# Layer 1's scores as 64-row tiles into two banks by turns, with narrower key spreads and a new stage order

### What does this kernel compute?

```python
x = rms_norm(hidden_states, ln_in_w)
mixed = jnp.where(vm, x @ v_qkv, x @ l_qkv)
q, k, v = jnp.split(mixed, 3, axis=-1)                 # 16 heads of 16
q, k = apply_rotary(q, k, position_ids, l)
ctx = sdpa(q, k, v, causal=True)
hidden_states = residual + jnp.where(vm, ctx @ v_dense, ctx @ l_dense)
ci = rms_norm(hidden_states, ln_post_cross_w)
cq = heads(ci @ cq_w, NH, CHD)                         # 16 heads of 8
ck, cv = jnp.split(encoder_outputs @ ckv_w, 2, axis=-1)
cctx = sdpa(cq, ck, cv, causal=False)
hidden_states = hidden_states + cctx @ cdense_w
mi = rms_norm(hidden_states, ln_post_attn_w)
v_out = jax.nn.silu(mi @ v_gate) * (mi @ v_up) @ v_down
l_out = jax.nn.silu(mi @ l_gate) * (mi @ l_up) @ l_down
hidden_states = hidden_states + jnp.where(vm, v_out, l_out)
```

### Which lines change?

The keys of self attention are spread four-fold instead of eight-fold: the mask tells only which of 4 heads a partition has within its half of 64 partitions. The cross keys, which were spread twice (8 heads each for c = 0 and c = 1), are spread once, with 8 masks within each half. The scores are then formed by tiles of 64 rows: partitions 0 to 63 give scores into one bank and 64 to 127 into another, and the two are issued by turns. Bank i therefore holds the heads of partition half i, so the attention-value matmuls are indexed anew; their result for both halves goes into one bank ("pv") and is copied by one ScalarE instruction. The cross spread has a place of its own in K1 and no longer waits for the self scores. The lists of stages of all four engines and the bank uses are written anew, in all layers.

```diff
-        K1 = tiles("k1", [P, NC, NB, NH // NC, S])
+        K1 = tiles("k1", [P, 2, NC * NB * 4, S])
+        K_self = [t[:, 0].rearrange("p (c b h) s -> p c b h s", c=NC, b=NB) for t in K1]
+        K_cross = [t[:, 1].rearrange("p (b h) s -> p b h s", b=NB) for t in K1]

-    c[:, C_HS:C_HS + PR] = r[:, None] // HD1 == np.arange(PR)
-    c[:, C_HC:C_HC + NH] = r[:, None] // HDC == np.arange(NH)
+    c[:, C_HS:C_HS + 4] = r[:, None] % 64 // HD1 == np.arange(4)
+    c[:, C_HC:C_HC + 8] = r[:, None] % 64 // HDC == np.arange(8)

-        def spread_keys(eng, g, c, src, own):
-            shape = [P, NB, NH // NC, S]
+        def spread_keys(eng, to, src, own, n):
+            shape = [P, NB, n, S]
             keys = src.rearrange("p (b s) -> p b s", b=NB).unsqueeze(2).broadcast_to(shape)
-            return eng.tensor_tensor(K1[g][:, c], keys, own.unsqueeze(1).unsqueeze(3).broadcast_to(shape), ALU.mult)
+            return eng.tensor_tensor(to, keys, own.unsqueeze(1).unsqueeze(3).broadcast_to(shape), ALU.mult)

         def spread_self(eng, g, c):
-            return spread_keys(eng, g, c, KT[g][:, c, :], cst[:, C_HS:C_HS + NH // NC])
+            return spread_keys(eng, K_self[g][:, c], KT[g][:, c, :], cst[:, C_HS:C_HS + 4], 4)
-        def spread_cross(eng, g, c):
-            return spread_keys(eng, g, c, KcT[g][:], cst[:, C_HC + c * NH // NC:C_HC + (c + 1) * NH // NC])
+        def spread_cross(eng, g):
+            return spread_keys(eng, K_cross[g], KcT[g][:], cst[:, C_HC:C_HC + 8], 8)

-            def l1_s(g, c):
-                ps, done = fill(pe, f"s{c}", g)
+            def l1_s(g):
+                to = [fill(pe, f"s{i}", g) for i in range(2)]
                 read(pe, "qT", g)
-                pe.wait_ge(s1[g][f"k{c}"], 1)
-                nc.tensor.matmul(heads(ps[:]), bf_masks[:, C_I2T:C_I2T + P],
-                                 bf_masks[:, C_CAUSAL:C_CAUSAL + S].unsqueeze(1).broadcast_to([P, NH // NC, S]),
-                                 start=True, stop=False)
-                for b in range(NB):
-                    last = nc.tensor.matmul(ps[of_sequence(b), :], qT[g][:, c, of_sequence(b)],
-                                            K1[g][:, c, b].rearrange("p h s -> p (h s)"), start=False, stop=True)
-                last.then_inc(done, 1)
+                pe.wait_ge(s1[g]["k0"], 1)
+                pe.wait_ge(s1[g]["k1"], 1)
+                for ps, _ in to:
+                    nc.tensor.matmul(heads(ps[:]), bf_masks[:, C_I2T:C_I2T + P],
+                                     bf_masks[:, C_CAUSAL:C_CAUSAL + S].unsqueeze(1).broadcast_to([P, NH // NC, S]),
+                                     start=True, stop=False)
+                for c in range(NC):
+                    for b in range(NB):
+                        last = [nc.tensor.matmul(to[i][0][of_sequence(b), c * 4 * S:(c + 1) * 4 * S], qT[g][half(i), c, of_sequence(b)],
+                                                 K_self[g][half(i), c, b].rearrange("p h s -> p (h s)"), start=False, stop=c == NC - 1)
+                                for i in range(2)]
+                for i in range(2):
+                    last[i].then_inc(to[i][1], 1)

-            def l1_pv(g, c):
-
-                ps, done = fill(pe, f"pv{c}", g)
+            def l1_pv(g, i):
+
+                ps, done = part_of("pv", g, i, 2)
                 read(pe, "v", g)
-                read(pe, f"t{c}", g)
+                read(pe, f"t{i}", g)
...
             def l1_dense(g, c):
                 ps, done = part_of("dense", g, c, NC)
                 pe.wait_ge(s_w1[2], 16)
-                read(pe, f"pv{c}", g)
+                read(pe, "pv", g)
...
-            def l1_cs(g, c):
-                ps, done = fill(pe, f"c{c}", g)
-                pe.wait_ge(s1[g][f"k{c}"], 2)
+            def l1_cs(g):
+                to = [fill(pe, f"c{i}", g) for i in range(2)]
+                pe.wait_ge(s1[g]["kc"], 1)
                 read(pe, "cq", g)
                 for b in range(NB):
-                    last = nc.tensor.matmul(ps[of_sequence(b), :], qT[g][:, 0, of_sequence(b)],
-                                            K1[g][:, c, b].rearrange("p h s -> p (h s)"), start=True, stop=True)
-                last.then_inc(done, 1)
+                    last = [nc.tensor.matmul(to[i][0][of_sequence(b), :], qT[g][half(i), 0, of_sequence(b)],
+                                             K_cross[g][half(i), b].rearrange("p h s -> p (h s)"), start=True, stop=True)
+                            for i in range(2)]
+                for i in range(2):
+                    last[i].then_inc(to[i][1], 1)
```

The stage lists, for instance a stretch of TensorE's in layer 2:

```diff
             m_q(2, 1, 0)
-            m_k(3, 0, 0)
             m_q(2, 1, 1)
+            m_s(2, 1, 0)
             m_pT(2, 0, 0)
-            m_s(2, 1, 0)
+            m_k(3, 1, 1)
             m_pT(2, 0, 1)
             m_s(2, 1, 1)
             m_pv(2, 0, 0)
             m_pv(2, 0, 1)
-            m_v(3, 0, 0)
+            m_v(3, 1, 1)
             m_pT(2, 1, 0)
             m_wo(2, 0, 0)
+            m_wo(2, 0, 1)
+            m_v(3, 0, 0)
             m_pT(2, 1, 1)
-            m_wo(2, 0, 1)
             m_pv(2, 1, 0)
             m_pv(2, 1, 1)
```

More of the change, by code:

```diff
@@ L226, in build_program @@
         xn_of = [t[:].rearrange("p (n d) -> p n d", n=2) for t in PT[0]]
-        flat = [t[:].rearrange("p c b h s -> p (c b h s)") for t in K1]
+        flat = [t[:].rearrange("p w h s -> p (w h s)") for t in K1]
+        K_self = [t[:, 0].rearrange("p (c b h) s -> p c b h s", c=NC, b=NB) for t in K1]
+        K_cross = [t[:, 1].rearrange("p (b h) s -> p b h s", b=NB) for t in K1]
         Q = [t[:, 0:PR * P].rearrange("p (r t) -> p r t", r=PR) for t in flat]
@@ L704, in _ @@
             l0_scores(0)
-            l0_scores(1)
             l0_gate_x(0)
             l0_probs(0)
-            l1_ckv(1)
+            l0_scores(1)
             l0_read(0)
             setup_rope(0)
+            l1_ckv(1)
+            l0_gate(0)
             l0_probs(1)
-            l0_gate(0)
-            l0_read(1)
-            m_k(2, 1, 0)
             setup_shares(0)
             l0_gate_x(1)
+            l0_read(1)
+            m_k(2, 1, 1)
             l0_gate(1)
-            m_v(2, 1, 1)
+            m_k(2, 1, 0)
+            m_v(2, 0, 1)
+            l1_xT(0)
             m_k(2, 0, 0)
-            m_k(2, 1, 1)
-            l1_xT(0)
-            l1_ckv(0)
             l1_qk(0, 0)
             l1_qk(0, 1)
-            l1_v(0)
             l1_qT(0, 0)
             l1_xT(1)
+            l1_v(0)
+            m_v(2, 1, 1)
             l1_qT(0, 1)
-            m_v(2, 1, 0)
[L730 to L736, removed]
+            l1_qk(1, 0)
+            l1_s(0)
+            l1_v(1)
+            m_v(2, 0, 0)
+            l1_qk(1, 1)
+            m_v(2, 1, 0)
+            l1_pT(0, 0)
             l1_qT(1, 0)
-            l1_pT(0, 0)
             l1_pT(0, 1)
-            l1_qT(1, 1)
             l1_pv(0, 0)
             l1_pv(0, 1)
+            l1_qT(1, 1)
+            l1_ckv(0)
             l1_dense(0, 0)
             l1_dense(0, 1)
-            l1_s(1, 0)
-            l1_s(1, 1)
+            l1_s(1)
             l1_x2T(0)
             l1_cq(0)
-            m_v(2, 0, 1)
             l1_pT(1, 0)
-            l1_cs(0, 0)
-            l1_cs(0, 1)
+            l1_cs(0)
             l1_pT(1, 1)
@@ L755, in _ @@
             l1_pv(1, 1)
+            m_k(2, 0, 1)
             l1_dense(1, 0)
@@ L761, in _ @@
             l1_cpv(0, 1)
+            l1_cd(0)
             l1_x2T(1)
-            l1_cd(0)
+            m_k(3, 0, 0)
             l1_cq(1)
-            l1_cs(1, 0)
             l1_x3T(0)
-            l1_cs(1, 1)
+            l1_cs(1)
             l1_gu(0, 0)
-            l1_cpT(1, 0)
             l1_gu(0, 1)
             l1_cpT(1, 1)
+            l1_cpT(1, 0)
+            l1_cpv(1, 1)
             l1_cpv(1, 0)
-            l1_cpv(1, 1)
             l1_cd(1)
@@ L800, in _ @@
             m_pv(2, 0, 1)
-            m_v(3, 0, 0)
+            m_v(3, 1, 1)
             m_pT(2, 1, 0)
             m_wo(2, 0, 0)
+            m_wo(2, 0, 1)
+            m_v(3, 0, 0)
             m_pT(2, 1, 1)
-            m_wo(2, 0, 1)
             m_pv(2, 1, 0)
             m_pv(2, 1, 1)
-            m_k(3, 1, 1)
+            m_x2T(2, 0)
+            m_v(3, 1, 0)
             m_wo(2, 1, 0)
-            m_x2T(2, 0)
+            m_w1(2, 0, 0)
             m_wo(2, 1, 1)
-            m_v(3, 1, 1)
             m_w1(2, 0, 1)
             m_v(3, 0, 1)
+            m_k(3, 1, 0)
             m_x2T(2, 1)
-            m_w1(2, 0, 0)
-            m_k(3, 0, 1)
-            m_w1(2, 1, 0)
             m_w2(2, 0, 0)
             m_w2(2, 0, 1)
+            m_w1(2, 1, 0)
             m_w1(2, 1, 1)
+            m_k(3, 0, 1)
+            m_xT(3, 0)
             m_w2(2, 1, 0)
-            m_xT(3, 0)
-            m_k(3, 1, 0)
             m_w2(2, 1, 1)
@@ L833, in _ @@
             m_s(3, 1, 0)
+            m_s(3, 1, 1)
             m_pT(3, 0, 0)
-            m_v(3, 1, 0)
+            m_pT(3, 0, 1)
```

(280 more changed lines are left out.)

32 lines of the change are left out of this document (16 added, 16 removed), and 48 rows, old and new, of the table BANK_USES.

### Where does the old version spend its time?

The page is one execution under the profiler, slowest core; times in us unless marked ns, Lnnn a source line. Parts: engine busy times, 40 slices in busy tenths (PEclk is TensorE's granted clock), DMA queues, the critical chain, the costliest instruction groups (busy, mean ns, idle before and its releaser), DMA issues.

```text
span 184.5 us, 4598 instructions; the slowest of 8 cores (182.0 to 184.5 us)
## 1 busy us (share of the span) xinstructions
PE 161.2 (87%) x1780; PEld 125.1 (68%) x1780; DVE 121.0 (66%) x269; ACT 120.4 (65%) x358; POOL 93.7 (51%) x92
## 2 busy tenths in 40 slices
PE   0899989899858766969999999999999999978893
PEld 0687876367224333948796787789799986967792
DVE  0062368998889818776779695757647687567631
ACT  2245778578779877746460369969886598973440
POOL 8910368496995898977793143546305300042000
PEclk9999999999999999999999999999999999999999
DMA  5999999999900180000048400000000000000001
GB/s 90 293 333 322 334 338 357 318 343 334 299 24 0 43 306 0 4 0 0 4 124 281 169 4 0 4 0 5 0 4 0 4 0 4 0 4 0 4 0 57
DMA packets 4196, 20.30 MB, mean 110 GB/s; under 512 B 592, under 2 KB 1488, under 8 KB 2512
## 3 DMA queue, kind: packets, MB, share of 16 engines
q1 hardware_dynamic: 4176, 20.02, 33.4%
HBM read 19.75 MB, written 0.26 MB: 109 GB/s over the span
## 4 chain that ended last, share of the span: by engine, by line
PE 60%; DVE 14%; ACT 10%; issue 6%; POOL 5%; DMA 2%; SPq 0%; POOLq 0%; ACTq 0%
PE bank_C L373 16%; PE bank_A L373 11%; PE bank_D L373 10%; PE bank_B L373 10%; ACT e L946 5%; POOL wA L1636 3%; PE bank_A L650 2%; DMA cst<-in_constants 2%; DVE e L1351 2%; DVE mx L1333 2%; DVE k L323 2%; POOL wB L1636 1%; PE bank_A L502 1%; DVE mx L1336 1%; PE bank_C L502 1%
## 5 line engine op out<-in xcount | busy, mean ns | idle before, releaser
L1636 POOL TENSOR_TENSOR wA<-wA 128x512 f16<-128x512 f32 x34 | 40.9, 1214 | 37.8 <-ACT wA L862 31.5
L1636 POOL TENSOR_TENSOR wB<-wB 128x512 f16<-128x512 f32 x16 | 19.6, 1231 | 9.9 <-ACT wB L862 9.8
L1600 POOL TENSOR_TENSOR stats<-stats,neghalf 128x1 f32<-128x1 f32 x16 | 9.1, 569 | 12.8 <-DVE stats L1226 12.0
L1351 DVE TENSOR_TENSOR e<-e,mx 128x512 f32<-128x512 f32 x16 | 12.5, 784 | 0.5
L862 ACT ACTIVATE wB<-wB 128x512 f16<-128x512 f32 x16 | 10.1, 636 | 3.6 <-POOL wB L1636 3.6
L373 PE MATMUL bank_A<-wB,at 128*128 128x256 f16 x96 | 11.6, 272 | 0.0
L1410 DVE CAST wA<-wA 128x512 f16<-128x512 f32 x18 | 10.1, 585 | 1.5 <-POOL wA L1636 1.5
L946 ACT ACTIVATE e<-bank_A,mx 128x64 f32<-128x64 f32 x32 | 9.5, 329 | 1.5 <-DVE mx L1336 1.5
L862 ACT ACTIVATE wA<-wA 128x512 f16<-128x512 f32 x16 | 10.1, 637 | 0.5 <-POOL wA L1636 0.4
L373 PEld LDWEIGHTS bank_A<-wB,at 128*128 128x128 f16 x96 | 9.2, 98 | 1.3 <-issue 0.4
L1605 POOL TENSOR_SCALAR stats<-stats 128x1 f32<-128x1 f32 x8 | 2.5, 307 | 14.5 <-ACT pT L878 14.4
(11 more groups left out here) (335 smaller groups left out, 460.1 us busy)
## 6 DMA issues: line engine op xcount, KB each, us to landing
wB<-in_w SPq DMA_DIRECT2D x5, 1024.0 KB, 31.8
wA<-in_w SPq DMA_DIRECT2D x5, 1024.0 KB, 16.9
wA<-in_w SPq DMA_DIRECT2D x2, 1536.0 KB, 11.4
wA<-in_w SPq DMA_DIRECT2D x1, 1792.0 KB, 27.3
wA<-in_w SPq DMA_DIRECT2D x2, 512.0 KB, 9.0
w<-in_w_gate SPq DMA_DIRECT2D x1, 512.0 KB, 6.4
wB<-in_w SPq DMA_DIRECT2D x1, 512.0 KB, 7.6
w<-in_w SPq DMA_DIRECT2D x1, 512.0 KB, 9.7
```

What stands on the lines that cost most here:

```text
L1351: nc.vector.tensor_tensor(heads(e[c][g][:]), heads(e[c][g][:]), mx[c][g][:, 0, :].unsqueeze(2).broadcast_to([P, NH // NC, S]), ALU.mult).t ...
L1600: nc.gpsimd.tensor_tensor(stats[g][:, 9:10], stats[g][:, 8:9], neghalf[:], ALU.pow).then_inc(sems["r"], 1)
L1636: nc.gpsimd.tensor_tensor(lo, loaded_chunk(n, i), hi, ALU.subtract).then_inc(s_split[n], 1)
```

### What were the times without the change?

| | before |
|---|---|
| time, median of 3 runs | 185.0 us (184.86 to 185.09) |
| the profiled execution | 186.35 us |
| its span, slowest core (8 cores: 182.0 to 184.5) | 184.5 us |
| PE busy | 161.2 us (87%) |
| PE weight loads | 125.1 us (68%) |
| DVE busy | 121.0 us (66%) |
| ACT busy | 120.4 us (65%) |
| POOL busy | 93.7 us (51%) |
| granted TensorE clock, mean | 1.000 |

### Did it help?

Change in run time: +0.86%.

| | before | after |
|---|---|---|
| time, median of 15 runs beside each other | 185.17 us | 186.82 us |
| ratio after to before | | 1.0086, interval 1.0063 to 1.0109 |
| span of the profiled execution, slowest core | 184.5 us | 185.8 us |
| span of the median core, over the timed runs | 182.7 us | 182.4 us |
| cores with a span above 184 us | 5% | 23% (26 of 112) |

The change makes the kernel 0.9% slower. The median core became 0.3 us faster; it is the slowest core, which sets the time, that became slower. (The figures of the cores before come from the runs beside the first experiments; beside the later ones only 1% were above 184 us.) Every ratio and every figure of the cores here leaves out executions that were more than 1.5% above the fastest of their kernel, or in which one die was slower as a whole.

What follows compares the result with a forecast made beforehand. From 30 to 83 us no single engine is full; after that TensorE is busy 98%. 185.0 - 4.0 - 0.9 - 0.5 + 0.5 = 180.1, given as 180.9 us because some is lost to VectorE; range 177.8 to 184.4.

Steps and rivals of the forecast that it cites:

- The step of the prediction that failed: Score matmuls: four quadrants overlap, a pair costs about 1.0 us instead of 2.0; four pairs save 4.0 us ahead of 83 us.
- The weight loads: Score matmuls: 64 ns per instruction of the media scores (1.09 us for 16) says weight loads don't forbid the overlap.
- The self spread: Ahead of the first scores: halving takes about 1.4 us off 2.97 us; only the 0.9 us TensorE wait comes back.
- The cross spreads: Two of 2.0 us become one, freeing GpSimd of 4 us and more for feed-forward weight splits; 0.5 us gained.
- The single attention-value bank: In attention, the dense matmul must wait for both halves: 0.5 us lost.
- Layers 2 and 3: The new order there was put at nothing, since TensorE is full there.
- The forecast's other side: Row halves don't overlap, scores stay 2.0 us a pair, TensorE waits 2 to 3 us in layers 2 or 3: 186.5 us; slower 0.10.

Runs made afterwards that it cites:

- the first experiments: Follow-ups beginning with the changed kernel plus 18 extra bf16 products in three TensorE idle waits around 46 to 55 us; that one measured 1.0027 of the kernel before.

### Why was the prediction wrong?

The forecast was 180.9 us; the kernel went from 185.2 to 186.8 us, ratio 1.0086 (1.0063 to 1.0109).

**The main cause of the slowdown** is TensorE's clock, lost in two places. With extra matmuls that hold it in both, the changed kernel took 0.9990 (0.9972 to 1.0008) of the kernel before; held only in the middle 1.0027, only at the start 1.0032. Each is worth 0.5 to 0.6% by these ratios (0.3 to 0.4% by the medians), and together they are the whole loss; the intervals of the single ones (0.9990 to 1.0064 and 0.9993 to 1.0070) overlap, so their shares are rough. The clock explains why the kernel became slower. It doesn't explain why the forecast gain stayed away: with the clock held in both places the time was level with before and not 4 us below. The kernel before, helped at the start in the same way, did not gain (1.0037).

- *In the middle.* Scores that took 2.0 us of TensorE take 1.0 us, but the next work, the transposes behind the second norm, comes when VectorE, ScalarE and GpSimd are done with the residual and the norm. Its distance from the dense matmul ahead is the same before and after (5.2 and 5.1 us). The saved microsecond became idle time: that wait is 1.77 us where it was 0.37 to 0.46 us, with 0.81 us (as before) and 1.05 us following, and the media value matmul of 1.0 us that used to stand between them had been moved away. On all eight cores the granted clock then fell from 1.00 (2.4 GHz) to 0.50 (1.2 GHz) for 3.4 or 6.8 us. With that matmul left in its place, in a kernel with the new score tiles in the old order, the clock fell behind the scores on three of eight cores only. The cost is 0.5 to 0.7 us on the cores with the long fall (157.9 and 158.1 us from layer 1's first transposes to the end, 157.4 us with the clock held, for the cores that come late from the start). The Trainium skill, page "TensorE: Matmul & The Clock Gate", Part 1, describes such a gate, where the throttled state is the default and activity releases it; the trace agrees with the direction: the clock fell where TensorE had idled, and stayed at 1.00 where extra matmuls filled the waits.
- *At the start.* The new layer 0 order has cores that still run at half speed 9 us after their first matmul (a group of four gate matmuls takes 2.08 instead of 1.13 us) and reach layer 1 after 18.2 to 18.5 us, the others after 15.7 to 16.8 us: 8 of 32 cores, against 1 of 24 with the old order. With eight cores, nearly every run has such a core (in 14 of 15 executions a core was above 184 us), and the slowest sets the time. The old order, put back alone, removed them, but cost the others 1 us, and the kernel stayed at 1.0075.

**The step of the prediction that failed** is that 4.0 us less of TensorE work would come off the time. The size was right: a pair of score tiles fell from 2.0 to 1.0 us, so the quadrants overlap as foretold. That it lay on the path was wrong. Before, the first bank of a pair was full after 1.0 us and VectorE's maximum, the first step of the softmax, started on it; after, both banks are formed by turns and are full after 1.0 us. The first bank, which VectorE waits for, comes no sooner. The second comes 1 us sooner, and VectorE isn't free to read it. VectorE in the kernel before, on a core where the scores began at 48.66 us:

```profile
49.78 0.69 DVE L1333 TENSOR_REDUCE mx<-bank_D 128x8 f32<-128x512 f32 x1
50.51 0.69 DVE L1338 TENSOR_TENSOR e<-bank_D,mx 128x512 f32<-128x512 f32 x1
51.12 0.69 DVE L1333 TENSOR_REDUCE mx<-bank_A 128x8 f32<-128x512 f32 x1
```

and in the changed kernel with the clock held by extra matmuls in the middle, where they began at 48.68 us:

```profile
49.83 0.69 DVE L1350 TENSOR_REDUCE mx<-bank_B 128x8 f32<-128x512 f32 x1
50.55 0.69 DVE L1355 TENSOR_TENSOR e<-bank_B,mx 128x512 f32<-128x512 f32 x1
51.16 0.68 DVE L1350 TENSOR_REDUCE mx<-bank_B 128x8 f32<-128x512 f32 x1
```

The two agree within 0.05 us in every line: the softmax is where it was. The cleanest case is the kernel with the new tiles in the old order, which took 1.0097 of the kernel before. On its cores with the clock at 1.00, VectorE's first maximum came 1.13 to 1.15 us after the start of the scores in three of the four pairs, where it had come 1.12 to 1.14 us after it; in the fourth, the first tile's self scores, it came after 1.54 us where it had come after 1.76 us on seven of eight cores. The Trainium skill, page "TensorEngine Tiling (Array Packing)", section "PSUM Bottleneck", has the rule: tiling speeds up TensorE but not the evacuation of PSUM, the memory of these banks. This case agrees: about 1.0 us saved in a pair, and 0.0 us behind it in three of four. (The weight loads were foretold not to forbid the overlap, rightly; the figure read for it was off, as 1.09 us for 16 media scores is 68 ns each and not 64.)

**The self spread.** Foretold 0.9 us, from a wait that one core had. That was the profiled core, where VectorE's first spread took 2.97 us; on the other seven it took 1.22 us and TensorE didn't wait ahead of the first scores at all. The spreads did halve (VectorE 1.22 and 2.97 us to 0.68 and 1.15 us), but the stretch up to the first scores became only 0.25 us shorter in the median (11.1 to 10.9 us).

**The cross spreads.** GpSimd's work fell by 6.0 us as foretold, or more. TensorE's wait ahead of the feed-forward went from 0.99 to 0.86 us: it waits for VectorE's split of the activations, not for GpSimd's weights. Foretold 0.5 us.

**The single attention-value bank.** Foretold as 0.5 us lost; this term was too small. Before, the dense matmul began 0.50 to 0.57 us after the end of ScalarE's last copy of the transposed probabilities, since it needed only the first half of the attention-value result. With the new tiles in the old order it began 1.35 us after it, on all eight cores and for both token tiles: about 0.85 us later each, 1.7 us in sum. That is more than the whole loss of that kernel on cores whose clock never fell (146.7 us from the first scores to the end, before 145.4 us). In the changed kernel it was 1.44 us for the first tile, and for the second 2.25 us and more, as the new order puts a media key matmul of 1.0 us there: with the clock held, and the second tile's scores at the same time as before, it began at 60.58 us where it had begun at 58.94 us.

**Layers 2 and 3.** Foretold as nothing. From the first feed-forward matmul to the end it was 108.9 us before and 109.3 us after, although a media key matmul of 1.0 us had been moved ahead of it; TensorE's waits behind 85 us rose from 3.1 to 5.5 us, all on VectorE (the longest 1.27 us, second norm of layer 3). With the old order there the stretch from layer 2's first query to the end went from 80.8 to 79.7 us, but the kernel stayed at 1.0046: the media key matmul that went back with it had been holding the clock, which now fell a second time on all eight cores, between 65 and 74 us.

**The forecast's other side.** It gave 186.5 us, near the 186.8 us measured, for row halves that don't overlap and a new wait of 2 to 3 us in layers 2 or 3. That the figures meet is luck: the halves did overlap. The waits there did grow, by 2.4 us in sum, but that stretch became only 0.4 us longer.

What stays open: why a quarter of the cores leave the slow start late in the new order and the others don't. No run took the tiles without the single attention-value bank, so what they would be worth then isn't shown.

### What carries over to other kernels?

A faster matmul is worth what its first reader gains. Where a group fills two banks and the reader takes them one after the other, halving the group by filling both at once leaves the first bank where it was; find the time at which the reader's first instruction starts, and ask whether it moves. Merging two results into one bank for the sake of one copy makes the first reader wait for the second half; here that cost more than the copy it saved. Before a wait is counted as a gain, look for it on the other cores: the 0.9 us stood on one of eight. TensorE time saved ahead of a wait turns into idle time, and may cost the clock for the work behind it: leave a filler in that place. With eight cores, look at the slowest and at the spread, not at the median core alone.

### What was not expected of the hardware?

- Four 64x64 fp32 tiles overlap in full: 16 instructions of 256 columns took 1.09 us, where 4 of 512 columns in two column halves took 1.08 us. Their 16 weight loads of 129 to 133 ns each, 2.1 us in sum, lay within the same time.
- Idle time of 1.77, 0.81 and 1.05 us within 4.8 us was followed by 6.8 us at half clock on that core; 18 bf16 products of 0.16 us in those waits kept it at 1.00.
- Of cores that run the same program, some took 9 us from the first matmul to full speed and others 4 to 5 us, and the mean granted clock doesn't show it: in the run with the middle held, two late cores had 1.000. The durations of the first matmuls do.
